# Spare matrix products between the routing search and the first expert, with three moves in the order of the work

## What was changed

TensorE gets products whose results nothing reads (`spare`, 512 columns of bf16 each into a bank that later work overwrites): 10 after the last attention unit, 18 after the last projection, 6, 16, 2, 12, 5 and 2 around the index work and the first expert's transposes. ScalarE runs one gelu on a single column right behind the search. VectorE does the masks of expert 3 (the fourth) ahead of expert 1's gate. GpSimd issues the last chunk of expert 7's gather behind the scatter of expert 5 and no longer ahead of it.

```diff
+            nc.scalar.activation(silu[:, 1, 0:1], b2_sb[:, 0:1], ACT.Gelu_apprx_tanh)
...
             scatter(4, 0)
-            gather(7, range(CC))
+            gather(7, range(0, 3))
             scatter(5, 1)
+            gather(7, range(3, CC))
             scatter(6, 0)
...
             index(2, 0, 1)
+            prepare(3, 1)
             gates(1, 1, 0)
-            prepare(3, 1)
             index(3, 1, 1)
...
+            def spare(n):
+
+                for _ in range(n):
+                    mm(s_ps[:, 3, :], blk[:, :], low[:, :].rearrange("p (a n) -> p a n", a=1).to_broadcast([P, T, P]),
+                       start=True, stop=True)
...
             weigh(bl, UNITS - 1)
+            spare(10)
             for i in range(2):
                 project(bl, i)
+            spare(18)
...
             mm(m_ps[:, 1, 2:4], blk[:, :], cnt2[:, :], start=True, stop=True).then_inc(s["off_done"], 1)
+            spare(6)
             pe.wait_ge(s["pos_ready"], 1)
...
                 for t in range(TILES):
+                    if t == RT and isinstance(e, int) and e == 0:
+                        spare(2)
...
                 for c in range(CC)[half_tiles(i)]:
+                    if c == 1:
+                        spare(5)
                     pe.wait_ge(gathered[0][c], 16)
...
+            spare(16)
             pe.wait_ge(s["slot_ready"], 1)
-            for e in range(2):
-                indices(e, e)
+            indices(0, 0)
+            spare(12)
+            indices(1, 1)
 
             first_rows_t(0, "half_t_done")
+            spare(2)
```

## What the kernel has to compute

```python
route_prob = jax.nn.softmax(xf @ Ws + bs, axis=-1).T          # 8 x 4096
route_vals, routes = jax.lax.top_k(route_prob, k)             # k = 512 for each expert
xin = xf[routes]
h = jax.nn.gelu(jnp.einsum('ekd,edf->ekf', xin, W1) + b1[:, None, :])
out = jnp.einsum('ekf,efd->ekd', h, W2) + b2[:, None, :]
out = out * route_vals[..., None]
final = jnp.zeros((N, D), dtype=x.dtype).at[routes.reshape(-1)].add(out.reshape(-1, D))
...
x = x + gb * _L0_ffn_ref(h, ...)
```

## The kernel as it stood

| what | value |
|---|---|
| median of 3 runs | 475.97 us (475.39 to 476.06) |
| the profiled execution's own time, and its span | 476.46 us, 474.6 us |
| TensorE, VectorE, ScalarE, GpSimd busy | 77%, 63%, 65%, 41% of the span |
| granted TensorE clock, 296 to 300 us and 300 to 304 us | 1.00 and 0.86 |
| granted TensorE clock, every stretch read from 304 to 360 us | 0.50 |
| granted TensorE clock, 360 to 397 us | 0.85 |
| ScalarE's table load ahead of the first gelu, at 361.58 us | 1.28 us |
| indirect DMA of gathers (L710), GpSimd | 32, mean 1053 ns |
| indirect DMA of scatters (L724), GpSimd | 32, mean 1654 ns |

### Profiler output for the unedited kernel

One profiled execution on the slowest core, in us unless ns is written; L12 is line 12 of the kernel. 1 busy time (PEld: TensorE's weight loads), 2 busy tenths in 40 slices (PEclk: granted clock), 3 DMA queues, 4 the chain that ended last, 5 costly groups with the idle time before them and its releaser, 6 DMA issues.

```text
span 474.6 us, 7382 instructions
## 1 busy us (share of the span) xinstructions
PE 367.5 (77%) x2368; PEld 135.3 (29%) x2368; DVE 299.6 (63%) x902; ACT 309.0 (65%) x389; POOL 195.6 (41%) x190
## 2 busy tenths in 40 slices
PE   3489899899899999999999999420127996987840
PEld 2213233233232233233233122210015653443320
DVE  4756749859769769769769554679985562440100
ACT  1288999999999998998998999225503342241310
POOL 6634324334334235235135012010007588888754
PEclk9879999999999999999999999755555899797985
DMA  4663303133133132232222200131002355453522
GB/s 113 160 218 96 92 23 82 56 104 80 50 108 83 57 101 77 68 93 68 72 67 68 73 22 1 60 106 37 1 1 81 101 116 104 107 97 58 103 22 22
DMA packets 41023, 36.16 MB, mean 76 GB/s; under 512 B 4460, under 2 KB 38540, under 8 KB 40724
## 3 DMA queue, kind: packets, MB, share of 16 engines
q1 hardware_dynamic: 33972, 28.41, 20.9%
q0 software_dynamic: 6144, 6.43, 8.1%
q10 hardware_dynamic: 864, 0.79, 0.7%
HBM read 14.33 MB, written 8.54 MB: 48 GB/s over the span
## 4 chain that ended last, share of the span: by engine, by line
PE 43%; DVE 19%; ACT 10%; issue 10%; POOL 9%; DMA 4%; ACTq 1%; POOLq 1%; DVEq 0%
PE pv_ps L1455 16%; PE s_ps L1441 11%; ACT probs L478 10%; POOL out L724 7%; DVE qk_aug L1174 4%; PE pv_ps L1629 2%; PE m_ps L1465 2%; DVE k_rest L798 2%; PE m_ps L1376 2%; PE m_ps L1369 2%; PE m_ps L1353 2%; DVE k_part L800 2%; PE s_ps L1619 2%; POOL qk_aug L710 2%; PE s_ps L1606 1%
## 5 line engine op out<-in xcount | busy, mean ns | idle before, releaser
L478 ACT ACTIVATE probs<-s_ps 128x1024 f32<-128x1024 f32 x256 | 252.7, 1025 | 31.0 <-PE s_ps L1441 30.2
L1455 PE MATMUL pv_ps<-probs,v_aug 128*32 128x512 f32 x1024 | 137.2, 608 | 0.1
L1441 PE MATMUL s_ps<-qk_aug 64*128 64x512 bf16 x512 | 100.3, 391 | 16.0 <-ACT probs L478 8.6
L1441 PEld LDWEIGHTS s_ps<-qk_aug 64*128 64x128 bf16 x512 | 24.6, 93 | 154.7 <-ACT probs L478 119.7
L724 POOL DMA_INDIRECT out<-more,idx_out x32 | 52.9, 1654 | 14.3 <-issue 8.8
L710 POOL DMA_INDIRECT qk_aug<-h_rows,idx_in x32 | 33.7, 1053 | 58.3 <-issue 53.5
L882 DVE STREAM_TRANSPOSE pv_sb<-pv_ps 128x512 f32<-128x512 f32 x32 | 22.7, 710 | 26.1 <-PE pv_ps L1455 26.1
L595 POOL TENSOR_SCALAR ve<-mv 128x4 f32<-128x4 f32 x15 | 3.4, 229 | 71.3 <-DVE mv L768 70.4
L614 POOL CAST q_part<-qf 128x512 bf16<-128x512 f32 x7 | 7.5, 1067 | 57.7 <-DVE qf L791 57.7
L1629 PE MATMUL pv_ps<-probs,more 128*128 128x512 f32 x56 | 30.2, 687 | 0.0
L1455 PEld LDWEIGHTS pv_ps<-probs,v_aug 128*32 128x32 f32 x1024 | 20.2, 108 | 30.3 <-issue 29.1
(11 more groups left out here) (207 smaller groups left out, 555.3 us busy)
## 6 DMA issues: line engine op xcount, KB each, us to landing
qk_aug<-q_part SPq DMA_DIRECT2D x48, 128.0 KB, 2.4
qk_aug<-k_part SPq DMA_DIRECT2D x42, 128.0 KB, 2.4
h_rows<-h2e SPq DMA_DIRECT2D x8, 528.0 KB, 3.2
more<-in_w SPq DMA_DIRECT2D x16, 256.0 KB, 3.4
mod_b<-mod_rows SPq DMA_DIRECT2D x2, 1280.0 KB, 7.7
x_in_sb<-in_x SPq DMA_DIRECT2D x8, 256.0 KB, 3.2
out<-x SPq DMA_DIRECT2D x8, 256.0 KB, 2.3
qk_aug<-k_part ACTq DMA_DIRECT2D x6, 128.0 KB, 3.5
```

Of the source, the lines that this page charges most:

```text
L478: nc.scalar.activation(probs[u % 4][:, 2 * half:2 * half + 2, :], s_ps[:, 2 * half:2 * half + 2, :], ACT.Exp).then_inc(s["exp_done"], 1)
L1441: ins = mm(s_ps[:, 2 * half + j, :], k_aug[b.par][rows_of, pair_of, kt * P:(kt + 1) * P], q_aug[b.par][rows_of, pair_of, :], start=True, s ...
L1455: ins = mm(pv_ps[32 * j:32 * j + VC, hg % 2, :], v_aug[b.par][:, kt, hg * HG + j, :], probs[u % 4][:, j, :], start=kt == 0, stop=kt == T - ...
```

## Forecast, written ahead of the run

From the first scatter on, GpSimd's list of indirect transfers was taken to bound the kernel. A front gain of 4.5 us and a tail loss of 8.3 us summed to +3.8 us, about 479.8 us, range 476.2 to 482.8.

## Timing with the edit

Run time went up by 0.94%.

The changed kernel took 480.40 us (480.22 to 480.85), 1.0094 times the kernel before (95% interval 1.0077 to 1.0112): slower by about 4.4 us. The profiled execution took 480.25 us, with a span of 478.4 us.

What follows compares the result with a forecast made beforehand.

Steps and rivals of the forecast that it cites:

- The tail's term: From scatter 5 on: the moved chunk makes scatter 6 wait for expert 6's second layer, a loss of 8.3 us.
- Its parts: At scatter 6: 6.2 us of delay beyond the slack and 2.5 us of low TensorE clock, 8.7 us in all.
- the step to 8.3: At the tail: the 8.7 us in all was taken as 8.3 us.
- The low clock behind some 8 us of idle time: TensorE at the tail: eight products take 6.18 us and not 3.67 after idling, 2.5 us more.
- The front's term: Start of the expert stage: GpSimd's list of indirect transfers starts about 4.5 us sooner, perhaps only 2.
- The stalls before gathers 2 and 3: GpSimd waits 1.90 and 1.99 us for row numbers, 0.30 being usual; 3.3 us of stall should go.
- the 1.2 us ahead of them: Before the gathers: last projection, transposes and index products at the higher clock add about 1.2 us of gain.
- this danger: At the front: spare products may delay real ones, so the gain may be 2 us and not 4.5.
- The rivalling course in the prediction: Front gains 7 us by shorter routing, tail loses only 6.2 as the clock holds: 475.2 us; faster given 0.10.
- The 1.25 us that the moved chunk fills: GpSimd behind scatter 5: the moved chunk fills 1.25 us of the wait before scatter 6.

## Review

### Why the prediction was right, and which of its terms were off

The prediction said that the change gains time at the front of the expert stage and loses more at its tail: -4.5 and +8.3 us, 479.8 us in all. The kernel took 480.40 us, 1.0094 of before (1.0077 to 1.0112).

The main cause of the measured loss is the place of one DMA. The last 128 rows of expert 7 are gathered behind scatter 5. TensorE's program has the transposes of expert 7's rows ahead of expert 6's second layer, so that layer, and with it scatter 6, waits for a chunk that it doesn't need: TensorE idled 8.63 us and GpSimd 10.33 us. With this move as the only edit the kernel took 483.37 us (1.0162); with the move undone and the rest of the change kept it took 472.57 us (0.9931). The two parts add up to the whole. With the chunk late but expert 6's second layer and results placed ahead of its transpose, the kernel took 473.67 us (0.9955). So the order behind the chunk costs 6.7 of the 7.8 us between 480.40 and 472.57; the other 1.1 us stay with the late chunk, for which expert 7's own layers and the last scatter still wait.

That the total came out within 0.6 us of the measured time is in part luck: the gain at the front was taken 1.1 us too large and the loss at the tail 0.8 us too large, and the two errors nearly cancel.

The tail's term was 8.3 us and came out at 7.5 us (scatter 6's start, set right for the lead of the front), or 7.4 us with the move alone. Its parts came to 8.7 us, and the step to 8.3 was made without a reason. Two of the parts were too high. The chunk was taken to be issued 7.9 us later. It was 7.57, since scatter 5 issued in 7.24 us and not 7.59. The low clock behind some 8 us of idle time was priced at 2.5 us, from eight products that took 6.18 us. But these stood behind three shorter waits in the kernel before:

```profile
428.06 0.30 PE L1594 MATMUL m_ps<-cst,qk_aug 128*128 128x128 f32 x1 [1.60 <-DMA qk_aug<-h_rows,idx_in]
429.37 0.44 PE L1594 MATMUL m_ps<-cst,qk_aug 128*128 128x128 f32 x1 [1.01 <-DMA qk_aug<-h_rows,idx_in]
430.58 0.45 PE L1594 MATMUL m_ps<-cst,qk_aug 128*128 128x128 f32 x1 [0.77 <-DMA qk_aug<-h_rows,idx_in]
```

The longest such wait there is shorter too: behind 5.61 us of idle time, the eight products from 404.65 us on took 5.62 us. Behind the 8.63 us after the change eight products took 5.11 us, so that the low clock cost 1.44 against the 3.67 of the high one; with the move alone they took 5.32 us. With 34 spare products in the idle time the same layer took 3.67 us and the kernel 478.54 us (1.0049), which puts the clock at about 1.5 to 2 us of the whole loss at the tail.

The front's term was 4.5 us. It came out at 3.4 us of time (475.94 to 472.57 with the chunk put back) and at 3.77 us at the first scatter in the profiles; the profiled execution of the kernel before, 476.46 us, was 0.5 us above its median. The stalls before gathers 2 and 3 went as forecast, 3.05 of 3.3 us (1.90 to 0.47, 1.99 to 0.37). The step that was too large is the 1.2 us ahead of them, for the last projection, the transposes and the index products at the higher clock: the first gather started only 0.66 us sooner (355.48 to 354.82). Up to 312 us the clock stayed at 2.4 GHz, where it had fallen after 300 us in the kernel before, and the search began 0.87 us sooner (316.70 to 315.83). Through the search it was at 1.2 GHz in both. The masks of expert 0 then began 0.88 us sooner (350.09 to 349.21), each 1.22 us long. But the 16 spare products ahead of expert 0's index products were still running when the first mask was there, at 350.43:

```profile
346.58 4.54 PE L1398 MATMUL s_ps<-low,blk 128*128 128x512 bf16 x16
351.05 0.67 PE L1597 MATMUL m_ps<-qk_aug,more 128*64 128x16 bf16 x16
```

The index products began 0.6 us behind that mask. So what the higher clock gave in that step, the spare products took back, and of the 0.88 us 0.66 were left. The prediction named this danger, but priced the 4.5 us without it.

The prediction gave the gain at the front to the clock, the table and the masks together. The runs say how far that holds. The spare products alone gave nothing that can be measured (1.0000, 0.9981 to 1.0020), table and masks alone 0.9981 (0.9962 to 1.0000), all three 0.9931. So they give more together than one by one. Why is shown only in part. The profile with spare products alone shows one reason: TensorE has the numbers for gather 2 in time, but expert 3's masks still wait on VectorE for expert 1's rows, and gather 3 then stalls 2.45 us, more than the 1.99 of before. But that profile is of the fastest execution, 2.2 us below the median, and its first scatter came 2.90 us sooner than before; what took these gains away in most executions stays open. How much of the pair is the table's load wasn't measured; without the early load, but with the spare products, the first gelu came right behind the 1.28 us load, at 361.84 us, where the copy ahead of the load had ended at 360.52.

The rivalling course in the prediction, a front of 7 us by faster routing and a tail of 6.2 us at a clock that holds, didn't come about: the front was half of that, and the clock in the tail fell to 1.2 GHz. Where 34 spare products held it up, scatter 6 came 6.1 us late, counted from the first scatter, so the price for that case was right. The 1.25 us that the moved chunk fills ahead of scatter 6 are real (the wait fell from 2.58 to 1.36 us once nothing else held scatter 6) but worth nothing where scatter 6 waits for its data 7.5 us longer.

### What to carry to other kernels

Before a transfer is moved later in an engine's list, find what waits for it in the programs of the other engines, and then everything that stands behind that wait, needed or not. Read the slack from the profile, here the time between the gating of a result and the scatter that uses it, less the 0.8 us that the scatter needs to begin: 1.7 us beside a delay of 7.6. Changes to two engines that feed one list can give more together (0.9931 here) than one by one (1.0000 and 0.9981), so try them as a pair before dropping either.

### What the runs showed of the hardware

- The moment at which TensorE's clock rises isn't the same in every execution. With the same program up to that point it rose between 370 and 372 us in the profile of the kernel before and between 364 and 366 us in the profile with the later chunk alone. The kernel before took 474.69 to 478.63 us in its executions beside two of these runs. One profile of each kernel is therefore no ground for differences of 2 us in such a stretch. The Trainium skill ("TensorE: Matmul & The Clock Gate", section "What's actually happening") calls the count of slow products at a kernel's start run-variable. These rows agree in kind: here the moment differs between two executions in the middle of a kernel.
- The clock held at 1.00 through a wait for DMA when spare products ran in it (34 of them in 7.50 us, 1.23 us of idle time behind them), and fell to 0.50 in the same wait without them (8.63 us).
- A load of gelu's table took 1.28 us, and the gelu began 0.01 us behind it (360.55 and 361.84, with spare products alone). The Trainium skill ("ScalarE: Activation LUTs", section "What ACT_TABLE_LOAD costs") gives about 1283 ns for the load, which agrees, and 1380 ns for a drain beside it, which these rows don't show.
